# Two attentions of an eight-core layer kernel: queries and keys kept on chip as two FP32R parts on 32 rows per head

## The diff under test

The projection becomes a part of `attend`'s block. q and k are split into two FP32R parts, `high` and `low`. A stack of four heads (128 rows, 32 for each head) is made on chip: two matmuls with a 0/1 matrix `select` copy the parts to their rows, ScalarE copies the result from PSUM to `QS` or `KS`. Three groups of 8 rows hold the three products of parts, two more rows the shift. The maxima use `QX`, in which the rows of one head are placed by DMA into zeros, so that they contract over all 128 rows with `KS` of four heads. The scores contract over the 32 rows of one head, the two heads of a pair next to each other, and the maxima between pairs rather than between heads. `pM` has three banks in place of two and takes the place of `pX`. The layer norms spread their factors with a broadcast operand and the identity in place of a diagonal matrix that VectorE made.

```diff
-                for a in range(PARTS):
-                    r = a * PARTS * HD
-                    for qb in range(QBLK):
-                        part = q_parts[a, qb, heads, :].rearrange("(d j) n -> d (j n)", j=GRP)
-                        sp.dma_start(QS[r:r + PARTS * HD, qb, g], part.partition_broadcast(PARTS)).then_inc(q_loaded[g], 16)
...
-                for a in range(PARTS):
-                    sp.dma_start(QS[STACK + a:STACK + a + 1, qb, g].rearrange("o j (t q) -> o (j t) q", q=P),
-                                 shift_parts[:, a, :]).then_inc(shift_placed[n % 2], 16)
+                for a in range(2):
+                    sp.dma_start(QS[3 * HD + a:P:32, qb, g].bitcast(F32).rearrange("j (t q) -> j t q", q=P),
+                                 shift_parts[:, a, :].bitcast(F32)).then_inc(shift_placed[n % 2], 16)
...
+            def place_queries(n):
+                qb, g = steps[n]
+                sp.wait_ge(stack_read, stacks.index((0, qb, g)) + 1)
+                if n >= 2:
+                    sp.wait_ge(slot_filled, slot_of[("max", n - 2, NM - 1)] + 1)
+                for j in range(GRP):
+                    sp.dma_start(QX[rows_of(j), n % 2, j].bitcast(F32), QS[rows_of(j), qb, g].bitcast(F32)
+                                 ).then_inc(qx_placed[n % 2], 16)
...
+            def stack(i):
+                side, u, g = stacks[i]
+                high, low, ready, count = src["parts"](side, u)
+                rows = slice(0, HD) if side and causal else slice(32 * g, 32 * g + 32)
+                bank = pS[i // 2 % 2][:, i % 2]
+                pe.wait_ge(ready, count)
+                pe.wait_ge(stack_read, max(i - 3, 0))
+                pe.matmul(bank, select[rows, 2 * side], high[rows], start=True, stop=False)
+                pe.matmul(bank, select[rows, 2 * side + 1], low[rows], start=False, stop=True).then_inc(stacked, 1)
...
-                pe.wait_ge(max_read, max(at - 1, 0))
-                mm = pe.matmul(pM[at % 2][:, 0:width], QS[:, qb, g, j, qt * P:(qt + 1) * P],
-                               KS[:, kg, min(j, KH - 1), kh * CH:kh * CH + width], start=True, stop=not diagonal)
+                pe.wait_ge(slot_read, max(at - SLOT_BANKS + 1, 0))
+                mm = pe.matmul(bank[:, 0:width], QX[:, n % 2, j, qt * P:(qt + 1) * P],
+                               KS[:, kg, kh * CH:kh * CH + width], start=True, stop=not diagonal)
...
-                            mm = pe.matmul(pS[h][:, k, c0:CH], KS[:, kg, min(j, KH - 1), i * P:(i + 1) * P],
-                                           QS[:, qb, g, j, c0:CH], start=True, stop=not causal)
-                            if causal:
+                            mm = pe.matmul(pS[h][:, k, c0:CH], KS[rows_of(j), kg, i * P:(i + 1) * P],
+                                           QS[rows_of(j), qb, g, c0:CH], start=True, stop=not causal)
+                        if causal:
+                            for k in range(2):
                                 mm = pe.matmul(pS[h][:, k, c0:c0 + P], ident_b[:, :], mask[:, 0, i % 2 * P:(i % 2 + 1) * P],
                                                start=False, stop=True)
-                            if k == 1:
-                                mm.then_inc(scores, 1)
-                            if k == 0 or h == 1:
-                                beside(SLOTS * i + 2 + h + k)
+                        mm.then_inc(scores, 1)
+                        beside(SLOTS * i + 2 + 2 * h)
...
+            for i in range(stacks_for[0], len(stacks)):
+                run_aside(2 * (i - stacks_for[0] + 1))
+                stack(i)
...
-                pe.wait_ge(diag_ready[u], 1)
-                pe.matmul(pA[u][:, :], ones[:, :], rs_diag[:, u], start=True, stop=True).then_inc(rs_spread[u], 1)
+                pe.wait_ge(rs_ready[u], 1)
+                for t in range(CH // P):
+                    mm = pe.matmul(pA[u][:, t * P:(t + 1) * P], rs[:, u, t:t + 1].to_broadcast([P, P]), ident[:, :],
+                                   start=True, stop=True)
+                mm.then_inc(rs_spread[u], 1)
```

More of the change, by code:

```diff
@@ L284, in attend, with head_projection, cols, qk @@
-def attend(nc, tag, RES, ident, w, q_parts, k_parts, v_rows, causal, guest=None):
+def head_projection(nc, d, XR, ident, ones_mean, w, sb, ps, sem, sem2, VS, lead):
+    cen = sb("cen", [P, 2, CH])
+    sq = sb("sq", [P, 2, CH])
+    ve = sb("ve", [P, 2, CH // P])
+    rs = sb("rs", [P, 2, CH // P])
+    xn = sb("xn", [P, 2, CH])
+    mhalf = sb("mhalf", [P, 1])
+    qkn = sb("qkn", [P, 2, 2, CH])
+    high = sb("high", [P, 2, 2, CH], F32R)
+    low = sb("low", [P, 2, 2, CH], F32R)
+    NMS = 2 * CH // P * HEADS
+    ms = sb("ms", [P, 2, NMS])
+    rms_sb = sb("rms_sb", [P, 2, NMS])
+    rinv = sb("rinv", [P, 2, NMS])
+    rinv_wide = sb("rinv_wide", [P, 2, 2, CH // P, P])
+    w_sb = sb("w_sb", [P, 3 * P])
+    bias = sb("bias", [P, 2])
+    vbias = sb("vbias", [P, P])
+    head_mean = sb("head_mean", [P, HEADS])
+    gain = sb("gain", [P, 2])
+    pS, pM, pZ = ps
+    pA, pQ, pK, pV = pM[0:2], [pS[0][:, u] for u in range(2)], [pS[1][:, u] for u in range(2)], [pM[2][:, :], pZ[:, :]]
+    x_loaded, mean_loaded, ident_loaded = sem2("x_loaded"), sem("mean_l"), sem("ident_l")
+    w_loaded, mhalf_set = sem("pw_loaded"), sem("mhalf_set")
+    mean_ready, cen_ready, sq_ready, var_ready = (sem2(n) for n in ("mean_r", "cen_r", "sq_r", "var_r"))
+    ve_ready, rs_ready, xn_ready, qkv_ready = (sem2(n) for n in ("ve_r", "rs_r", "xn_r", "qkv_r"))
+    vn_ready, squares_ready, rs_spread = (sem2(n) for n in ("vn_r", "squares_r", "rs_spread"))
+    ms_ready, ms_read, rms_ready, rinv_ready = (sem2(n) for n in ("ms_r", "ms_read", "rms_r", "rinv_r"))
+    wide_ready, rms_spread, qkn_ready, hi_ready, lo_ready = (sem2(n) for n in ("wide_r", "rms_spread", "qkn_r", "hi_r", "lo_r"))
+    def cols(u):
+        return slice(u * CH, (u + 1) * CH)
+    def qk(u, s):
+        return lead["scratch"][:, u, s]
+    def squared(u, s):
+        return lead["scratch"][:, 2 + u, s]
+    def square_cols(u):
+        return lead["scratch"][:, 2 + u].rearrange("p s n -> p (s n)")
+    def sync(sp):
+        sp.dma_start(XR[:, cols(0)], d["x_t"][:, cols(0)]).then_inc(x_loaded[0], 16)
+        sp.dma_start(ones_mean[:, :], d["c_ones_mean"]).then_inc(mean_loaded, 16)
+        sp.dma_start(XR[:, cols(1)], d["x_t"][:, cols(1)]).then_inc(x_loaded[1], 16)
+        sp.dma_start(ident[:, :], d["c_ident"]).then_inc(ident_loaded, 16)
+        sp.dma_start(w_sb[:, :], w["Wqkv_t"]).then_inc(w_loaded, 16)
+        sp.dma_start(bias[:, :], w["bqk"]).then_inc(w_loaded, 16)
+        sp.dma_start(vbias[:, :], w["bv_row"].to_broadcast([P, P])).then_inc(w_loaded, 16)
+        sp.dma_start(head_mean[:, :], w["head_mean"]).then_inc(w_loaded, 16)
+        sp.dma_start(gain[:, :], w["gain"]).then_inc(w_loaded, 16)
+    def tensor(pe):
+        pe.wait_ge(mean_loaded, 16)
+        for u in range(2):
+            pe.wait_ge(x_loaded[u], 16)
+            pe.matmul(pA[u][:, :], ones_mean[:, :], XR[:, cols(u)], start=True, stop=True).then_inc(mean_ready[u], 1)
+        for u in range(2):
+            pe.wait_ge(sq_ready[u], 1)
+            for t in range(CH // P):
+                mm = pe.matmul(pA[u][:, t:t + 1], sq[:, u, t * P:(t + 1) * P], ones_mean[:, 0:1], start=True, stop=True)
+            mm.then_inc(var_ready[u], 1)
+        pe.wait_ge(ident_loaded, 16)
+        for u in range(2):
+            pe.wait_ge(rs_ready[u], 1)
+            for t in range(CH // P):
+                mm = pe.matmul(pA[u][:, t * P:(t + 1) * P], rs[:, u, t:t + 1].to_broadcast([P, P]), ident[:, :], start=True, stop=True)
+            mm.then_inc(rs_spread[u], 1)
+        pe.wait_ge(w_loaded, 16 * 5)
+        for u in range(2):
+            pe.wait_ge(xn_ready[u], 1)
+            pe.matmul(pQ[u], w_sb[:, 0:P], xn[:, u], start=True, stop=True)
+            pe.matmul(pK[u], w_sb[:, P:2 * P], xn[:, u], start=True, stop=True)
+            for t in range(CH // P):
+                mm = pe.matmul(pV[u][:, t * P:(t + 1) * P], xn[:, u, t * P:(t + 1) * P],
+                               w_sb[:, 2 * P:3 * P], start=True, stop=True)
+            mm.then_inc(qkv_ready[u], 1)
+        for u in range(2):
+            pe.wait_ge(squares_ready[u], 1)
+            for k in range(2 * CH // P):
+                mm = pe.matmul(pQ[u][:, k * HEADS:(k + 1) * HEADS], square_cols(u)[:, k * P:(k + 1) * P],
+                               head_mean[:, :], start=True, stop=True)
+            mm.then_inc(ms_ready[u], 1)
+        for u in range(2):
+            pe.wait_ge(wide_ready[u], 1)
+            for s, dst in ((0, pQ[u]), (1, pK[u])):
+                for t in range(CH // P):
+                    mm = pe.matmul(dst[:, t * P:(t + 1) * P], rinv_wide[:, u, s, t], ident[:, :], start=True, stop=True)
+            mm.then_inc(rms_spread[u], 1)
+        for u in range(2):
+            pe.wait_ge(vn_ready[u], 1)
+    def vector(dve):
+        for u in range(2):
```

(188 more changed lines are left out.)

562 lines of the change are left out of this document (149 added, 413 removed).

## The computation

```python
# full attention, on layernorm(x)
qkv = x @ Wqkv.T + bqkv;  q, k = rmsnorm(q, wq), rmsnorm(k, wk)      # per head, 8 features
z = softmax(einsum('bqhd,bkhd->bhqk', q, k)) @ v;  out = z @ Wo.T + bo
# multi-query causal attention, on layernorm(x)
latent = x @ Wc_down; q = latent @ Wq_up; k, v = split(latent @ Wkv_up)   # k, v: one head of 8
y = softmax(where(causal, einsum('bthd,bsd->bhts', q, k) / sqrt(8), -inf)) @ v;  out = y @ Wc_proj
x = x + attention;  x = x + local_transformer;  x = x + mqa;  x = x + fp4_mlp
```

## Baseline

| | |
|---|---|
| median of three runs | 1533.41 us |
| runs | 1529.54, 1533.41, 1656.49 us |
| profiled execution, its own time | 1534.92 us |
| its span (slowest core) | 1533.1 us |
| TensorE busy | 1324.1 us, 86% |
| VectorE busy | 1161.3 us, 76% |
| ScalarE busy | 918.2 us, 60% |
| granted TensorE clock, cores | 0.888 to 0.903 |

### One profiled run, no edit

How to read it: one execution, slowest core, us unless ns; L and a number is a source line. 1 busy time by engine, 2 the same in 40 slices (tenths; PEclk the granted TensorE clock), 3 DMA queues, 4 the chain that set the end, 5 groups by cost and what they waited for, 6 DMA issues and landing times. The chain is left out here.

```text
span 1533.1 us, 32364 instructions; the slowest of 8 cores (1512.8 to 1533.1 us)
## 1 busy us (share of the span) xinstructions
PE 1324.1 (86%) x12189; PEld 841.0 (55%) x12189; DVE 1161.3 (76%) x1862; ACT 918.2 (60%) x1583; POOL 881.4 (57%) x479
## 2 busy tenths in 40 slices
PE   7087999996689999999999999999999996559954
PEld 5011222222477777777777777777787774214422
DVE  2385786724999999999999999999999983256435
ACT  2114564562568877888788877788878772205621
POOL 0122234003999888988998999888988870000011
PEclk8556798896899999999999999999999997658965
DMA  1322000003245443544354445444534341010000
GB/s 40 91 63 55 2 2 1 2 1 112 72 109 132 96 110 86 138 95 98 97 122 91 98 101 128 98 107 104 132 84 84 84 89 23 14 39 16 3 1 7
DMA packets 250667, 108.38 MB, mean 71 GB/s; under 512 B 230015, under 2 KB 235727, under 8 KB 250098
## 3 DMA queue, kind: packets, MB, share of 16 engines
q1 hardware_dynamic: 250322, 105.73, 30.0%
q0 software_dynamic: 192, 0.59, 0.2%
HBM read 77.55 MB, written 28.13 MB: 69 GB/s over the span
## 5 line engine op out<-in xcount | busy, mean ns | idle before, releaser
L1521 POOL TENSOR_TENSOR lt_rn<-lt_ssg,lt_mhalf 128x16 f32<-128x16 f32 x96 | 278.1, 2903 | 40.3 <-DVE lt_ssg L1621 37.7
L633 DVE TENSOR_REDUCE att_row_max<-att_pM 128x1 f32<-128x512 f32 x352 | 220.8, 662 | 100.1 <-PE att_pM L452 81.1
L1529 POOL TENSOR_TENSOR lw_rot_c<-lw_qn,lt_tab_g 128x1024 f32<-128x1024 f32 x96 | 265.6, 2766 | 0.0
L563 ACT ACTIVATE att_PT<-att_pS 128x1024 f32<-128x1024 f32 (+3 forms) x192 | 167.7, 915 | 125.8 <-PE att_pS L531 96.7
L452 PE MATMUL att_pM<-att_KS,att_QS 75*128 75x512 bf16 x352 | 161.4, 466 | 78.9 <-DMA att_KS<-att_ones_row 37.3
L1639 DVE TENSOR_TENSOR lt_rot_s<-lw_qn,lt_tab_g 128x512 f32<-128x512 f32 x192 | 196.9, 1066 | 3.6
L581 POOL CAST att_shift_parts<-att_shift 16x128 bf16<-16x128 f32 x12 | 3.4, 279 | 283.6 <-DVE att_shift L643 283.6
L452 PEld LDWEIGHTS att_pM<-att_KS,att_QS 75*128 75x128 bf16 x352 | 36.5, 105 | 227.1 <-DVE att_row_max L633 119.1
L1628 DVE TENSOR_TENSOR lw_qn<-lt_raw,lt_rn 128x1024 f32<-128x1024 f32 x96 | 156.0, 1625 | 0.5 <-POOL lt_rn L1521 0.5
L1186 PE MATMUL lt_pP<-lw_w_hi,lt_x_hi 128*128 128x512 f32 x288 | 146.7, 509 | 8.7 <-DVE lw_w_lo L1586 4.8
L1545 POOL TENSOR_TENSOR lt_rot_s<-lt_rot_s,lw_rot_c 128x1024 f32<-128x1024 f32 x48 | 139.4, 2904 | 8.1 <-DVE lt_rot_s L1639 1.3
(11 more groups left out here) (282 smaller groups left out, 2712.2 us busy)
## 6 DMA issues: line engine op xcount, KB each, us to landing
lw_v_blk<-lt_v SPq DMA_DIRECT2D x384, 128.0 KB, 3.8
lt_v<-lt_v_sb SPq DMA_DIRECT2D x48, 512.0 KB, 4.5
lw_stage<-l_wqkv SPq DMA_DIRECT2D x30, 256.0 KB
att_QS<-q_parts SPq DMA_DIRECT2D x36, 96.0 KB
lw_w_o<-l_wo SPq DMA_DIRECT2D x6, 512.0 KB, 4.2
att_KS<-k_parts SPq DMA_DIRECT2D x12, 192.0 KB
lw_w<-l_w SPq DMA_DIRECT2D x6, 341.0 KB, 4.2
lw_w<-l_w SPq DMA_DIRECT2D x6, 192.0 KB, 4.8
```

The lines of the kernel that those rows point to most:

```text
L563: act.activation(PT[:, (2 * i + h) % 4, :, c0:CH], pS[h][:, :, c0:CH], ACT.Exp).then_inc(exps, 1)
L633: dve.tensor_reduce(row_max[:, j * QSLOT + qt, kh:kh + 1], pM[at % 2][:, 0:width], AX.X, ALU.max).then_inc(max_read, 1)
L1521: pool.tensor_tensor(rn[:, side], ssg[:, side], mhalf[:, :].to_broadcast([P, LH]), ALU.pow).then_inc(rn_ready, 1)
L1529: pool.tensor_tensor(rot_c[:, side], qn[:, side], bcast_mid(tab_g[:, 0, side, :], LH), ALU.mult).then_inc(rot_c_ready, 1)
```

## A guess before measuring

Taken as bounds: DRAM round trips before each attention's first maximum, and TensorE inside the steps. Savings of 27 + 8 + 10 + 4 + 16 + 6 = 71 us gave 1462 us, range 1425 to 1496 us.

## On the chip

New time over old: 0.9689, so faster.

The kernel takes 1483.19 us (median of four runs, 1477.71 to 1487.76) against 1531.47 us before (median of four, one run more than in the table above): a ratio of 0.9689, 95% interval 0.9632 to 0.9746, so 3.1% faster. The profiled execution's slowest core has 1486.0 us.

What follows compares the result with a forecast made beforehand.

Steps and rivals of the forecast that it cites:

- The steps: Both attentions' steps: paired heads' scores side by side free half of 97.0 us on TensorE; 2 us a step, 16 and 6.
- The wait of the first attention for its stacks: Before the first attention's first maximum: without the DRAM round trip, about 27 of 37.3 us saved, about 10 us staying.
- The 8.5 us: First attention: the first shifts' wait behind loads of the later heads goes, saving 8.5 us, entered as 8 in the sum.
- The second attention's front: Before the second attention's first maximum: without the DRAM round trip, about 10 us saved.
- The layer norms: Layer norms in four places: doing without the diagonal matrix gives about 4 us.
- TensorE was taken as the limit inside the steps, and VectorE as the next one: Inside the steps: TensorE busy 34.31 of 35 and 19.30 of 20 us; VectorE limits next, its reductions 21.9 us a step.
- The case with one chance in three: Steps: only their gain is cancelled, giving 1484 us; one chance in three.
- the other, in which a change of tiling costs 0.27 us net a tile: 96 key tiles: tiling changes eat the steps' 22 us and 26 us of the front's gain; about 1510 us, within 2% (0.07).

## Looking back

### Why the kernel is faster, and why its steps gave nothing

The main cause of the 48 us is that the way through DRAM ahead of both attentions is gone. Median over the cores, the first maximum of the first attention comes 30.2 us earlier and that of the second 10.0 us sooner behind its layer norm, of which some 2.5 us, in core 5 before and core 2 after, are the layer norm itself. No run puts the round trip back alone: this is read from the stretches and from TensorE's waits for those loads, 37.3 us before, which are gone. The steps, which were to add to it, gave nothing: together they take 8.0 us more. Point by point:

- The wait of the first attention for its stacks (37.3 us) was to shrink by 27 us. The first maximum comes 30.2 us sooner; 6.6 us went back before the first exponential, where thirteen stacks are now made between the maxima at a granted clock of 0.50 (the lower level). So 23.6 us, a little less than forecast.
- The 8.5 us in which the second step's shifts queued behind the loads of the later heads were to go, and went: no wait of that kind is left. The first attention's steps, 5.1 us shorter, include them.
- The second attention's front was to give 10 us. It gave 10.0 us to the first maximum and another 5.5 us to the first exponential, which were not in the sum; the third bank and the zero-padded maxima both act there and were not told apart.
- The layer norms were to give 4 us. The local transformer, with its layer norm, is 7.8 us shorter. The way from its first centred chunk to its first projection fell from 17.6 to 12.6 us (medians over the cores); another 2.6 us is the second layer, which took 149.8 to 149.9 us on every core before and 147.2 to 147.3 after; the cause was not traced.
- The steps were to give 2 us each, 22 us in all, as the scores of two heads (a pair), side by side on different rows, would halve the scores' time on TensorE. This is the step of the forecast that failed. The steps of the first attention gave 5.1 us, less than the shift wait that is gone from them, and those of the second took 13.1 us. A key tile (128 keys: four scores, four maxima and the value products) takes 3.18 us in the median of the first attention's steps, 3.09 before. The pairing is real: with both scores of a pair on the same rows (the second head's scores left out) the kernel takes 1534.63 us, 51 us more, and a key tile 3.63 us. But with scores over all 128 rows, one behind the other, a key tile takes 3.17 us and the kernel 1472.74 us, no more than with the pairs. What the pairs free, 0.46 us a tile, the three more changes between 32-row and 128-row matmuls in a tile take back. The Trainium skill, "TensorEngine Tiling (Array Packing)", Key Properties, says that different tiles can run in parallel and that a change of the mode drains TensorE; both agree with these runs, at 0.23 us gained for a pair and some 0.16 us lost for a change.
- TensorE was taken as the limit inside the steps, and VectorE as the next one. Before the change VectorE already held part of a tile: in two neighbouring tiles the maxima start 0.34 and 0.23 us late in all, as their weight loads wait for VectorE to free one of two banks. With three banks and scores over 128 rows the traced tiles have no such late start, and still take 3.17 us for 3.09: matmuls, now FP32R, follow each other every 0.23 us in place of 0.22, and lose 0.34 us next to the value products in place of 0.11. In the changed kernel VectorE is not the limit, but it becomes one as soon as TensorE is relieved: with both pairs of scores issued together, all four scores take 0.50 us, and the fourth maximum then waits for VectorE (12.9 us of such waits from 100 to 300 us), so that the kernel takes 1476.42 us, the same within the intervals.
- The clock was not in the forecast at all. In the last step of the second attention, which has no maxima, the granted clock is 0.54 to 0.63 on the eight cores (1.00 before), though TensorE is busy for 20.45 of 21 us in core 2. The step takes 23.2 us there against 15.1, and that is most of the 13.1 us that the second attention's steps lost. With scores over 128 rows the same step has a clock of 1.00 on every core and takes 17.2 us.

The forecast of 1462 us is 21 us below the 1483.19 us measured. The case with one chance in three, that the gain in the steps is cancelled, at 1484 us, is the one that came nearest; the other, in which a change of tiling costs 0.27 us net a tile, is above the 0.09 us by which the tile grew. But the agreement with 1484 us is partly chance: that case had no loss in the steps, and the second attention's 13.1 us were made up by 5.5 us at that attention's front and by the local transformer's 7.8 us. Besides, the slowest cores, by which the time goes, lie 47.1 us apart, the median cores 40.8.

Left open: why the second attention's other steps are 1.5 to 2 us longer at full clock also with scores over 128 rows (19.25 us for 17.7 in the third step). FP32R in place of bf16 matmuls, with bf16 masks between, is the difference that is left; it was not tried alone. The traces point to the short ones: in that step a score of 128 columns is followed by the next matmul after 0.12 to 0.13 us, before after 0.06. Nor is it settled whether the two kernels with the pairs together and with the scores over 128 rows are a little faster than the changed one: their first attention's steps take 220.8 and 220.3 us in place of 229.3, with the mean granted clock of a die (four cores) at 0.917 to 0.926 in place of 0.903 to 0.915, but their key tiles (3.14 and 3.17 us) are at most 0.04 us shorter and the intervals of the times overlap. What decides whether the last step keeps the full clock is open too: with the pairs together, the same matmuls ran in it at 1.00 on five cores and at 0.54 to 0.63 on three.

### What to carry to other kernels

Count the changes of tiling before counting what the tiling frees: here four scores on 32 rows cost no less than four over 128 rows, since each change between the two kinds costs about two thirds of what a pair gains. A wait ahead of a stage, which the list of TensorE's waits shows with one large number (37.3 us), was worth 23.6 us after what its replacement took. Inside a loop that three engines share, TensorE's work saved by issuing both pairs together went for the most part into a wait for the next engine, VectorE. So look in the list of waits, weight loads included, for who already holds the loop. And look at the granted clock of a stretch beside its busy share, also where TensorE looks full, and on every core.

### What the runs showed of the hardware

- 32-row matmuls can leave TensorE at the lower of its two clock levels. With scores and maxima on 32 rows the second attention ran at a granted clock of 0.50 (1.2 GHz) from 1360 to 1380 us, with TensorE busy for 20.00 of 20 us; with the maxima over 128 rows, mostly zeros, it was 1.00 (2.4 GHz). Without the zero-padded queries the kernel takes 77 us more, the largest effect of any part tried. But they do not always: with both pairs of scores together, the last step, which has 32-row scores and value products alone, ran at 1.00 on five cores and at 0.54 to 0.63 on three. The Trainium skill, "TensorE: Matmul & The Clock Gate", Part 1, says that the clock gate is set by how busy the engine has been recently; here the busy share of the profile is nearly full in all these cases, so it does not tell them apart.
- Four FP32R scores on four different groups of 32 rows, behind one another in the queue, take 0.50 us together, as long as two.
- VectorE can stand still beside GpSimd's memset: before, in the layer norm ahead of the local transformer, four small products took 4.39 us beside a memset (core 5), where four others in the same layer norm took 0.86 us. Two of the four end 0.08 and 0.15 us behind the memset's end, the others take 0.27 us each, and it is so on all eight cores. It does not hold for every instruction: of two subtractions that read PSUM (core 5), the one beside a memset of 3.51 us and the one behind it took 0.69 us each. The products and their memset:

```profile
364.27 0.86 DVE L891 TENSOR_SCALAR lt_ln_rs_diag<-ident,lt_ln_rs 128x128 f32<-128x128 f32 x4
...
365.40 3.94 POOL L1036 MEMSET lw_k_t<- 128x4608 f32 x1
...
365.48 4.39 DVE L891 TENSOR_SCALAR lt_ln_rs_diag<-ident,lt_ln_rs 128x128 f32<-128x128 f32 x4 [0.35 <-POOL lt_ln_rs L923]
```

The change took these products away, and with them a wait of TensorE (2.66 us in core 5).
